# Self-attention values written by blocks of keys, constant products and a power moved

**Profile.** One profiled execution on the slowest core, in us unless ns is written; L12 is line 12 of the kernel. 1 busy time (PEld: TensorE's weight loads), 2 busy tenths in 40 slices (PEclk: granted clock), 3 DMA queues, 4 the chain that ended last, 5 costly groups with the idle time before them and its releaser, 6 DMA issues.

```text
span 158.4 us, 5627 instructions
## 1 busy us (share of the span) xinstructions
PE 136.1 (86%) x2114; PEld 113.2 (71%) x2116; DVE 117.9 (74%) x349; ACT 101.6 (64%) x392; POOL 68.1 (43%) x128
## 2 busy tenths in 40 slices
PE   7869999999999999989999997727399999999500
PEld 7547687989989888878788786513038999999500
DVE  6768488488969969899898999355523899999620
ACT  4766787769868888898998885204006777776200
POOL 8739934201107116061240101565400288888880
PEclk9996999999999999999999999997869999999985
DMA  4931112259111620117976000691122331001000
GB/s 108 226 50 33 31 36 49 53 127 282 31 41 27 188 83 12 32 35 272 382 295 264 8 4 0 159 381 74 50 64 54 71 75 33 24 26 33 21 0 0
DMA packets 19669, 14.80 MB, mean 93 GB/s; under 512 B 8287, under 2 KB 17064, under 8 KB 19643
## 3 DMA queue, kind: packets, MB, share of 16 engines
q1 hardware_dynamic: 18347, 13.12, 28.4%
q0 software_dynamic: 864, 1.13, 2.3%
q10 hardware_dynamic: 432, 0.20, 0.8%
HBM read 7.24 MB, written 6.24 MB: 85 GB/s over the span
## 4 chain that ended last, share of the span: by engine, by line
PE 47%; POOL 18%; ACT 11%; DVE 10%; issue 8%; DMA 3%; POOLq 0%; DVEq 0%
PE ps L615 15%; POOL out L525 9%; PE ps L591 8%; ACT prob_x L889 8%; POOL rstd L530 6%; DVE pt L1032 4%; PE ps L543 4%; PE ps L621 3%; POOL slots L509 3%; PE ps L586 3%; DMA x<-in_x 3%; PE ps L550 2%; PE ps L630 2%; PE ps L804 1%; PE ps L644 1%
## 5 line engine op out<-in xcount | busy, mean ns | idle before, releaser
L615 PE MATMUL ps<-pt,vx 128*64 128x128 f32 (+2 forms) x448 | 34.7, 294 | 2.0 <-DVE pt L1032 1.8
L615 PEld LDWEIGHTS ps<-pt,vx 128*64 128x64 f32 x448 | 29.4, 211 | 7.1 <-issue 3.0
L889 ACT ACTIVATE prob<-ps,mx 128x64 f32<-128x64 f32 (+1 forms) x128 | 29.5, 381 | 1.8 <-DVE mx L1021 1.8
L889 ACT ACTIVATE prob_x<-ps,mx 128x77 f32<-128x77 f32 x128 | 29.3, 393 | 0.0
L486 POOL TENSOR_TENSOR rstd<-var_eps,neg_half 128x2 f32<-128x2 f32 x8 | 5.7, 707 | 52.2 <-DVE var_eps L1055 52.1
L840 ACT ACTIVATE av_all<-ps 128x256 f32<-128x256 f32 (+1 forms) x31 | 10.2, 332 | 27.3 <-PE ps L615 14.7
L977 ACT ACTIVATE pt<-ps,b_cur 128x128 f32<-128x128 f32 x60 | 17.1, 370 | 3.9 <-PE ps L804 3.9
L525 POOL DMA_INDIRECT out<-qx x15 | 16.0, 1064 | 3.0 <-issue 3.0
L804 PE MATMUL ps<-av_all,w_cur 128*128 128x128 f32 x120 | 16.4, 280 | 0.3 <-ACT av_all L840 0.3
L1032 DVE STREAM_TRANSPOSE pt<-prob_x 128x768 f32<-128x768 f32 x16 | 15.6, 974 | 0.3
L817 PE MATMUL ps<-w_all,pt 128*128 x120 | 15.7, 275 | 0.0
(11 more groups left out here) (168 smaller groups left out, 241.3 us busy)
## 6 DMA issues: line engine op xcount, KB each, us to landing
slots<-pad SPq DMA_DIRECT2D x8, 520.0 KB, 4.9
w_all<-in_L_ffn_w SPq DMA_DIRECT2D x4, 512.0 KB, 5.4
vx<-in_L_ffn_w SPq DMA_DIRECT2D x1, 2048.0 KB, 9.9
qx<-slots SPq DMA_DIRECT2D x15, 65.0 KB, 1.9
x<-in_x SPq DMA_DIRECT2D x2, 256.0 KB, 4.2
vx<-v_sb SPq DMA_DIRECT2D x16, 32.0 KB, 2.1
b_all<-in_L_ffn_b SPq DMA_DIRECT2D x1, 512.0 KB, 4.8
vx<-v_x SPq DMA_DIRECT2D x16, 32.0 KB
```

Of the source, the lines that this page charges most:

```text
L615: last = mm(o, vx[:, b, i, :, :, 2 * u + h].rearrange("p j w -> p (j w)"), blocks_of[:, h, first:first + step * (number - 1) + 1:step, :], ...
L889: last = nc.scalar.activation(o, bank(pair(m) + i)[:, at:at + size], ACT.Exp, bias=mx[:, m % 2, i, a:a + 1])
```

**Old kernel.**

- median of 3 runs: 158.82 us (158.71 to 158.83)
- the profiled execution: own time, span: 160.07 us, 158.4 us
- TensorE busy, mean granted clock: 136.1 us (86%), 0.951
- VectorE, ScalarE, GpSimd busy: 117.9, 101.6, 68.1 us
- self units: about 11 to 57 us
- cross units: about 57 to 99 us
- routing: about 95 to 119 us
- expert loop, its first up product: from 119.80 us
- exponentials of self units 0 and 1 begin: 13.22, 15.39 us
- the last of the eight scatters begins: 112.67 us

**Reference program.**

```
x = layernorm(x + self_attention(x, band=32) @ w_out + b_out)
x = layernorm(x + cross_attention(x, ctx) @ Wo.T + bo)
e = argmax(softmax(x @ gate_w)); g = that probability
y = gelu(x @ w1[e] + b1[e]) @ w2[e] + b2[e]
out = layernorm(x + g * y)
```

**Modification.** All eight self sequences now get their values from the small products by key blocks: two sequences, two, and then four. ScalarE copies each result by four copies of 32 partitions straight into `vx`; `v_sb`, its fills and its 32 DMAs are gone. GpSimd writes the ones of the other six sequences ahead of its queries. Six constant products (`filler`) stand ahead of the first scores; the key projection of the second half, the context transposes and the bias products each come one unit later; in the steady units ScalarE reads the values after the attention features and the next queries. In the routing the first batch of four scatters is split in two, with the last power between, the numbers of constant products change, and TensorE reads the packed digits within the expert loop. The core of the diff:

```diff
             pool.wait_ge(s_iota, 2)
             g.tensor_copy(row_f[:], row_i[:]).then_inc(s_const, 1)
             g.tensor_copy(rel[:], rel_i[:]).then_inc(s_const, 1)
+            def ones_of(seqs):
+                for j in range(J):
+                    g.memset(vx[Q * j:Q * j + Q, seqs, :, j, HD:HD + 1, :].rearrange("p b c w g -> p (b c) (w g)"), 1.0).then_inc(s_vx_ones, 1)
+
             g.memset(zero_of(slice(0, CH)), 0.0).then_inc(s_vx_zero, 1)
             pool.wait_ge(s_vx_zero, 1)
-            for j in range(J):
-                g.memset(vx[Q * j:Q * j + Q, 0:CH, :, j, HD:HD + 1, :].rearrange("p b c w g -> p (b c) (w g)"), 1.0).then_inc(s_vx_ones, 1)
+            ones_of(slice(0, CH))
             pool.wait_ge(s_vx_ones, J)
             pool.wait_ge(s_same_row, 1)
             g.tensor_copy(twice_bf[:].rearrange("p (h y) -> p h y", h=2), same_row[:].unsqueeze(1).broadcast_to([P, 2, Q])).then_inc(s_twice_bf, 1)
...
                                 qn[:, of_pair(k), :].rearrange("p b (a y) -> p (b a) y", y=Q),
                                 head_mask[:, J - 1:J], 1.0, ALU.mult, ALU.mult).then_inc(self_.s_qx_pool, 1)
 
+            pool.wait_ge(s_vx_zero, 2)
+            pool.wait_ge(s_vx_late, 2)
+            ones_of(slice(CH, B))
+            pool.wait_ge(s_vx_ones, 2 * J)
+            g.memset(ones_bf[:], 1.0).then_inc(s_sort_half, 1)
+            g.memset(wide[:], 1.0).then_inc(s_wide, 1)
             pool.wait_ge(s_head_mask, 1)
             queries(0)
             queries(1)
-            g.memset(ones_bf[:], 1.0).then_inc(s_sort_half, 1)
-            g.memset(wide[:], 1.0).then_inc(s_wide, 1)
-            pool.wait_ge(s_vx_zero, 2)
-            pool.wait_ge(self_.s_v_sb, 1)
-            spread_head(self_, g, 0, J - 1, s_vx_last)
             g.memset(neg_half[:], -0.5).then_inc(s_neg_half, 1)
             g.iota(rank_i[:], pattern=[[-1, E]], base=E, channel_multiplier=0).then_inc(s_rank_i, 1)
             g.iota(x2_rows[:, :, TOKEN:RW].bitcast(I32), pattern=[[S, B], [0, 1]], base=0, channel_multiplier=1).then_inc(s_token, 1)
...
             pool.wait_ge(s_pt, 4)
             for k in range(NCH):
                 residual(k)
-            def sort_tiles(i):
-                first, end = BATCHES[i]
-                if i == 0:
+            def sort_tiles(i, first, end):
+                if first == 0:
                     pool.wait_ge(s_prefilled, 16 * -(-(SLOTS // P) // PACK))
                     pool.wait_ge(s_token, 1)
-                pool.wait_ge(s_normed, NCH + end // CH)
+                pool.wait_ge(s_normed, NCH + BATCHES[i][1] // CH)
                 pool.wait_ge(s_routed, 2 * i + 2)
                 for b in range(first, end):
                     g.indirect_dma_start(slots[:, :], bass.IndirectOffsetOnAxis(ap=slot_of[:, b:b + 1], axis=0), x2_rows[:, b, :], None).then_inc(s_sorted[i], 16)
...
                 if n < NCH:
                     residual_pair(n)
                 if n == PAIRS - 2:
-                    sort_tiles(0)
-            sort_tiles(1)
-            sort_tiles(2)
+                    sort_tiles(0, 0, CH)
+            sort_tiles(0, CH, 2 * CH)
+            sort_tiles(1, *BATCHES[1])
+            sort_tiles(2, *BATCHES[2])
 
             out_rows = out.rearrange("b s d -> (b s) d")
             def rows_out(j):
...
             def project(w, x_t, half, n, to_bank, s):
                 mm(bank(to_bank)[:, 0:ROWS * n], w, x_t[:, halves(half), 0:n], start=True, stop=True).then_inc(s, 1)
 
-            self_rows = w_v[:].rearrange("p j m -> p (j m)")
-
-            def project_values(c, first, number, to_bank):
-                by_rows = self_rows if c.masked else c.w[2]
-                for i in range(number):
-                    last = mm(bank(to_bank)[0:c.n_keys, i * D:(i + 1) * D], c.kv_t[:, first + i, 0:c.n_keys], by_rows,
-                              start=True, stop=True)
-                last.then_inc(c.s_v_ps, 1)
-
-
-            def project_first_values(to_bank):
-                for b in range(CH):
+            def project_cross_values(first, to_bank):
+                for i in range(ROWS):
+                    last = mm(bank(to_bank)[0:SK, i * D:(i + 1) * D], context_t[:, first + i, 0:SK], cross.w[2], start=True, stop=True)
+                last.then_inc(cross.s_v_ps, 1)
+
+
+            def project_self_values(first, number, to_bank):
+                for b in range(number):
                     for i in range(NQ):
                         at = (b * NQ + i) * HD * G
                         for j in range(J):
-                            last = mm(bank(to_bank)[Q * j:Q * j + Q, at:at + HD * G], xt[:, b, Q * i:Q * i + Q], w_v[:, j],
+                            last = mm(bank(to_bank)[Q * j:Q * j + Q, at:at + HD * G], xt[:, first + b, Q * i:Q * i + Q], w_v[:, j],
                                       start=True, stop=True, tile_position=(0, Q * j), skip_group_check=True)
                 last.then_inc(s_vx_ps, 1)
 
...
             project(self_.w[0], xt, 0, S, 2, self_.s_q_ps)
             project(self_.w[1], xt, 0, S, 3, self_.s_k_ps)
             pe.wait_ge(s_w_v, 1)
-            project_first_values(AV)
-            project_values(self_, CH, ROWS - CH, OUT)
+            project_self_values(0, CH, AV)
+            project_self_values(CH, CH, OUT)
+            pe.wait_ge(s_wide, 1)
+            filler(FEAT, 6)
             pe.wait_ge(s_band, 1)
             pe.wait_ge(s_twice_bf, 1)
             pe.wait_ge(s_xt[1], 1)
             scores(0)
             scores(1)
             pe.wait_ge(s_vx_first, J)
-            project_values(self_, ROWS, ROWS, AV)
+            project_self_values(ROWS, ROWS, AV)
             project(self_.w[0], xt, 1, S, 4, self_.s_q_ps)
-            project(self_.w[1], xt, 1, S, 5, self_.s_k_ps)
 
             def cross_weights():
                 pe.wait_ge(s_w_cross, 64)
-                pe.wait_ge(self_.s_v_sb, 1)
+                pe.wait_ge(s_vx_first, 2 * J)
                 for i in range(4):
                     last = tr(bank(OUT)[:, i * D:(i + 1) * D], w_cross[:, i, :], ident[:])
                 last.then_inc(s_wt_ps, 1)
...
                     scores(m + 2)
                 if m == 0:
                     cross_weights()
-                    pe.wait_ge(self_.s_v_sb, 2)
+                    pe.wait_ge(s_vx_first, 3 * J)
                 if m == 1:
+                    project(self_.w[1], xt, 1, S, FEAT, self_.s_k_ps)
+                if m == 2:
                     pe.wait_ge(self_.s_qn, 2)
                     pe.wait_ge(self_.s_kn, 2)
                     pe.wait_ge(s_context, 16)
                     pe.wait_ge(s_w_late, 16 * 6)
                     context_features()
-                if m == 2:
+                if m == 3:
                     pe.wait_ge(s_wt_sb, 1)
                     pe.wait_ge(s_small, 16 * 3)
                     for c in chains:
...
                         project(cross.w[1], context_t, half, SK, BACK + half, cross.s_k_ps)
                 if m == 4:
                     pe.wait_ge(cross.s_kn, 2)
-                    project_values(cross, 0, ROWS, OUT)
-                    project_values(cross, ROWS, ROWS, FEAT)
+                    pe.wait_ge(cross.s_out_bias, 1)
+                    project_cross_values(0, OUT)
+                    project_cross_values(ROWS, FEAT)
                 if n >= 0 and part == 0:
                     back(n)
                 if n >= 1 and part == 0:
...
                     next_queries(n - 1) if n <= NCH else gate(n - 1 - NCH)
                 if n >= 0 and part == 2:
                     project_out(n)
-                if m == 3:
-                    pe.wait_ge(cross.s_out_bias, 1)
-                    pe.wait_ge(s_wide, 1)
-                    filler(OUT, 1)
                 if m == 2 * UNITS - 1:
                     places(0)
                 values(m)
...
             features(last_pair)
             gate(NCH - 2)
             project_out(last_pair)
-            filler(SPARE, 5)
+            filler(SPARE, 8)
             places(1)
             normed_features(last_pair)
             gate(NCH - 1)
             filler(SPARE, 3)
             places(2)
-            filler(SPARE, 6)
+            filler(SPARE, 16)
 
             def features_of_block(j):
                 pe.wait_ge(s_xin[j], 16)
...
                               start=c == 0, stop=c == FC - 1)
                 last.then_inc(s_down_ps, 1)
 
+
+            packed = []
+
+            def load_digits(i):
+                packed.append(pe.value_load(packs[0:1, i:i + 1], min_val=0, max_val=E ** PACK - 1))
+
             pe.wait_ge(s_w2_all, 16 * 4)
-            pe.wait_ge(s_packs, 1)
-            packed = [pe.value_load(packs[0:1, i:i + 1], min_val=0, max_val=E ** PACK - 1) for i in range(2)]
-            filler(SPARE, 6)
             pe.wait_ge(s_sorted[-1], 16 * CH)
             filler(SPARE, 6)
             features_of_block(0)
             features_of_block(1)
             up(0, 0)
+            pe.wait_ge(s_packs, 1)
```

(84 more changed lines are left out.)

**Predicted.** The prediction took TensorE to bound the kernel, full until 56 us and without slack in the expert loop. From 158.8 us, plus 2.2 for the entry, less 1.2 for routing and 0.2 for reading order: 159.6 us, range 157.2 to 161.4.

**Effect.** New time over old: 1.0294, so slower.

The changed kernel takes 164.20 us (median of four runs, 162.40 to 168.07) against 158.82 us before. The ratio is 1.0294, with a 95% interval from 1.0225 to 1.0362: about 3% slower. Medians and ranges take in every execution; a ratio takes in only those within 1.5% of the fastest one of their kernel.

A forecast was written before the change was run, and what follows sets the result against it.

The forecast's parts named there:

- ScalarE's longer copies and the moved transposes make TensorE idle for about 3.9 us: Entry, self units: four ScalarE copies for each one and context transposes one unit later add about 3.9 us of TensorE idle.
- The constant products bring the full clock, 1.7 us come back, and the loss is 2.2 us: Entry: six constant products in the wait for queries restore the full clock, 1.7 us; against 3.9 us idle, 2.2 us lost.
- The first scores come at about the old time: Entry up to the first scores: no loss counted there; the first set of copies, 1.57 us, hidden before the first exponentials.
- The routing gives 2.5 us, less 1.3 us for reading the digits in the loop: Routing to expert loop: first up product 2.5 us earlier, packed digits read in the loop cost 1.3 us; net gain 1.2 us.
- Reading values after the next queries gives 0.2 us: Self units: ScalarE reading values after the next queries may bring 0.2 us.
- Slower was forecast: Whole kernel: 159.6 us against 158.8; slower 0.56, within 0.2% 0.10, faster 0.34.

**Why the direction was right and the size wrong.**

The main cause of the slowdown is the order: the key projection of the second half, the context transposes and the bias products each moved one unit later. Before, the context transposes stood on TensorE behind the scores of unit 3, and ScalarE never waited for them. Now they stand behind the scores of unit 4, which wait for ScalarE's exponentials of unit 2, and ScalarE, whose next work in order is to copy them, stands idle for 1.57 us. TensorE then waits 0.88 us for values that ScalarE reads behind the context columns and 0.47 us for exponentials, and then the granted clock falls to 0.50 from 31 to 37.3 us. From the values of unit 0 to those of unit 4 the changed kernel takes 18.62 us, the kernel before 13.14. With the old order alone put back it was 13.17 us. With the shift alone put into the kernel before it was 16.90 us, and the kernel took 163.65 us against 159.58 us. With GpSimd's fills held back, putting the old order back as well took the ratio to before from 1.0184 (1.0070 to 1.0299) to 0.9917 (0.9862 to 0.9973).

The second cause is the entry: the first scores came 3.62 us late, half of it by two projections at half pace, half by VectorE's query products beside GpSimd's fills. The 4.4 us that the spans differ by are these two losses, 8.73 us at the values of unit 4, less 3.4 us that the routing gives back and about 1 us gained around it. That is why a kernel that keeps the shift but sends the second half of the values through the staging tile again took 159.00 us, as long as before: it had the first scores 3.45 us sooner and no pause among small products.

Point by point:

- *ScalarE's longer copies and the moved transposes make TensorE idle for about 3.9 us.* The total came near, 3.5 us from 17.5 to 31 us, but by luck. Only 0.61 + 0.88 + 0.47 = 1.96 us of it are waits for ScalarE, before the scores of units 3 and 5 and the values of unit 2. Another 1.39 us is no wait for any engine: TensorE stops after 117 of 128 small products with no semaphore between. The pause came at the same product in all four kernels with direct values for the second half (1.39 to 2.12 us) and in none with the staging tile.
- *The constant products bring the full clock, 1.7 us come back, and the loss is 2.2 us.* This is one of two steps that failed. The waits were priced as idle time alone. Behind them the clock fell to 0.50 for 6.3 us with TensorE busy throughout, worth about 3.15 us more (an estimate: half of the stretch). The 1.7 us themselves hang on the execution: the clock was at 1.00 in the changed kernel where it had been 0.50 to 0.73, but it was at 1.00 too with the old entry and the routing changed alone, without those constant products; and with them, and the fills held back, it was 0.66 and 0.50 from 17 to 26 us. No run shows that the constant products bring the full clock. The stretch from first scores to the values of unit 0 was 0.37 us shorter in spite of the pause, but two of the four halves of the later projections, 1.1 us of work, had moved out of it.
- *The first scores come at about the old time.* This was taken for granted, the loss put at nothing, and it is the other step that failed: they came 3.62 us late. Half of it, 1.79 us, is the two projections at half their pace. The other 1.87 us is VectorE's query products, 3.43 us in place of 1.56. GpSimd no longer issues DMAs between 12.15 and 14.6 us, so its fills now start at 11.11 us, beside products that the slow projections had made late. With the fills held back the three products took 0.90 and 0.87 us. Beside the fills, in the changed kernel, the three took 1.03, 1.56 and 1.01 us, and each ended 0.15 us behind the end of a fill (0.95, 1.42 and 0.99 us). The Trainium skill, in the page SBUF — State Buffer, section SBUF: two separate sides, says that GpSimd and a VectorE instruction that needs the pair of ports they share shut each other out, and that the one which starts first holds the pair for its whole instruction; the rows agree, since each fill had begun first (11.11, 12.11 and 13.48 us, the products 11.18, 12.12 and 13.61). It is not the main cause: with the fills left as changed and the old order alone put back, the values of unit 4 followed those of unit 0 by 13.17 us, as before. With the fills held back alone the ratio was 1.0184 against 1.0294, with intervals that overlap, so its worth in the whole kernel isn't settled.
- *The routing gives 2.5 us, less 1.3 us for reading the digits in the loop.* Right in the mechanism, the gain too small and the cost too large. From the last values to the first up product it was 3.41 us less, of which 1.55 us is the last scatter; the rest, 1.86 us, goes with the constant products, which now end before the rows of the first block have come. Reading the digits cost nothing that shows: up products 0 and 1 are 1.07 us apart (1.08 before), and from the first power of the expert loop to the end it was 33.7 us (34.05 before). The routing alone in the kernel before took 157.12 us, a ratio of 0.9832 (0.9729 to 0.9935).
- *Reading values after the next queries gives 0.2 us.* The stretch from unit 4 to the last values was 0.66 us shorter; no run separates this edit.

The sum in the trace: +3.62 - 0.37 + 5.48 - 0.66 - 3.41 - 0.3 = +4.4 us, the difference of the spans. About 1 us of the 5.48 is the key projection that moved in from the stretch before; from the first scores to the values of unit 4 the changed kernel takes 25.49 us, with the old order alone put back 21.01. Slower was forecast, but by 0.8 us; it was 5.4 us in the medians. With the old order and the fills held back, the rest of the change makes 158.32 us, a ratio of 0.9917 (0.9862 to 0.9973). The routing alone gave at least as much, so no run shows that values written by key blocks for all sequences gain anything.

What stays open: why the first two projections ran at half pace. It shows in three of the four traced kernels in which VectorE no longer fills a staging tile at the start (the changed one, the one with the order put back, the one with order back and fills held), and in none of the four in which it does, among them the kernel before. Whether that fill matters or it is chance wasn't tried. Nor was the shift divided into its three parts. And it isn't known which waits are followed by a low clock: with the old order put back TensorE paused for 1.72 and 1.84 us among the small products and the clock stayed at 1.00, and with the fills alone held back it paused for 2.12 us and the clock fell.

**What to carry to other kernels.**

Before moving a piece of one engine's work by a stage, look up who consumes it in order: here a copy on ScalarE stood between two sets of exponentials, so a later producer stopped the whole ring. Price a new wait on TensorE with the clock that may fall behind it, which here cost more (about 3.15 us) than the waits for ScalarE (1.96 us). And when DMA issues leave an engine's queue, ask what that queue will now do earlier, and beside whom.

**What the runs showed of the hardware.**

- GpSimd's fills beside VectorE's products of 128x256 f32 from SBUF to SBUF: three took 3.43 us, against 0.87 us with nothing beside them. In the kernel before they took 1.56 us: the first alone took 1.04 us and ended 0.14 us behind a fill of 0.53 us. Maxima, which read PSUM, took 0.56 and 0.41 us beside a fill of 1.37 us in the kernel with the second half staged, the same as with no long fill beside them.
- 128 small matmul records in a row stop after the 117th for 1.39, 2.12, 1.84 and 1.72 us in four kernels. The first such row of 128 in the same kernels did not stop. As a possible reason, shown by no run here: the Trainium skill, in the page Advanced Engine Details and Errata, section ISA Cache, says that a line of an engine's instruction cache holds 256 instructions.
- The granted clock is recorded as 1.00 from 6.7 to 10.4 us of the changed kernel, while the projections took 3.75 us in place of 1.96, each weight load 0.34 us in place of 0.19, and the loads stood 0.85 us apart: the lengths that the same instructions have in the kernel before from 15 to 16 us, at a recorded 0.50. So the record can miss a slow stretch. The Trainium skill, in the page TensorE: Matmul & The Clock Gate, section Seeing it yourself, also warns that these records have been seen to be unreliable; the lengths of known instructions are the check.
